# Expert weights in loads of 1 MB into 23 places, and window bounds read between sorting products

## What was changed

A unit is now 1 MB: 64 units in all, eight for an expert, each of them one block in DRAM with 8 KB for each partition, because the host lays `w1` and `w2` out so. Each old place is two, and the space of `x_ext` becomes a 23rd one after its rows have been written out. A stage of a window is one such unit, so that places come free in halves. TensorE reads its nine bounds between the sorting products of batches 2 and 3. The rows are written out after the first window's rows have been copied. The context gets semaphores of its own, and two memsets replace twelve.

```diff
-NSLOT = RING + 1
-UNITS = 4
+HALVES = [(p, h) for p in (0, 2, 1, 3, 4, 5, 7, 6, 8, 9, 10) for h in range(2)]
+NSLOT = len(HALVES) + 1
+UNITS = 8
...
         def weight_room(j):
-            return ring[:, weight_place(j), :] if weight_place(j) < RING else work[:]
+            if j % NSLOT == len(HALVES):
+                return x_ext[:].rearrange("p b n -> p (b n)")[:, 0:2048]
+            p, h = HALVES[j % NSLOT]
+            place = ring[:, p, :] if p < RING else work[:]
+            return place[:, h * 2048:(h + 1) * 2048]
...
             def load_unit(j):
                 e, u = divmod(j, UNITS)
-                place = weight_room(j)
-                if u < 2:
-                    src = w1[e].rearrange("(d p) m -> p d m", p=P)[:, :, u * 1024:(u + 1) * 1024]
-                    dst = place.rearrange("p (d m) -> p d m", d=DCH)
-                else:
-                    src = w2[e].rearrange("(m p) n -> p m n", p=P)[:, (u - 2) * 8:(u - 1) * 8, :]
-                    dst = place.rearrange("p (m n) -> p m n", m=8)
-                sp.dma_start(dst, src).then_inc(place_loaded[weight_place(j)], 16)
+                src = w1[e, u] if u < 4 else w2[e, u - 4]
+                dst = weight_room(j)
+                sp.dma_start(dst, src).then_inc(place_loaded[j % NSLOT], 16)
...
+            after_fill(sp, ("xs", DCH - 1))
+            for b in range(NB):
+                after_read(sp, ("b2", b))
+            sp.wait_ge(xw_ready, 1)
+            for b in range(NB):
+                sp.dma_start(out[b * P:(b + 1) * P, :], x_sb[:, b, :]).then_inc(rows_written, 16)
+            for j in range(len(HALVES) - 6, len(HALVES)):
+                load_unit(j)
+            sp.wait_ge(rows_written, 16 * NB)
+            load_unit(len(HALVES))
             sp.wait_ge(windows_ready, 1)
...
-            one_ahead = UNITS * [stages_done] + CT * [y_summed]
-            for i, s in enumerate(one_ahead):
-                dve.memset(spare[:, i:i + 1], 0.0).then_inc(s, 1)
+            dve.memset(spare[:, 0:1], 0.0).then_inc(stages_done, UNITS)
+            dve.memset(spare[:, 1:2], 0.0).then_inc(y_summed, CT)
...
-            for batches in (range(0, 2), range(2, NB)):
-                for c in range(DCH):
-                    sorting(c, batches)
+            for c in range(DCH):
+                sorting(c, range(0, 2))
+            bounds = []
+            for c in range(DCH):
+                sorting(c, range(2, NB))
+                if c == 0:
+                    pe.wait_ge(windows_ready, 2)
+                for e in range(2 * c, 2 * c + 2 + c // 3):
+                    bounds.append(pe.value_load(win_i[0:1, e:e + 1], min_val=0, max_val=MAXW))
...
-            pe.wait_ge(windows_ready, 2)
-            bounds = [pe.value_load(win_i[0:1, e:e + 1], min_val=0, max_val=MAXW) for e in range(NE + 1)]
...
-                        hidden(e, w, 0, (0, 1, 2, 3))
-                        hidden(e, w, 1, (0, 1))
+                        hidden(e, w, 0, 0)
+                        hidden(e, w, 0, 1)
+                        hidden(e, w, 1, 0)
                         turn_hidden(w, 0, 0)
                         turn_hidden(w, 0, 1)
-                        hidden(e, w, 1, (2, 3))
-                        output(e, w, 0, (0,))
+                        hidden(e, w, 1, 1)
+                        output(e, w, 0, 0)
                         turn_hidden(w, 1, 0)
                         turn_hidden(w, 1, 1)
-                        output(e, w, 0, (1,))
-                        output(e, w, 1, (0, 1))
+                        output(e, w, 0, 1)
+                        output(e, w, 1, 0)
+                        output(e, w, 1, 1)
...
-        "w1": g["L0_ffn_W1"],
+        "w1": g["L0_ffn_W1"].reshape(NE, 2, 2, P, 2, 1024).transpose(0, 4, 1, 3, 2, 5).reshape(NE, 4, P, 2048),
-        "w2": g["L0_ffn_W2"],
+        "w2": g["L0_ffn_W2"].reshape(NE, 2, CT, HC, P, D).transpose(0, 1, 3, 4, 2, 5).reshape(NE, 4, P, 2048),
```

More of the change, by code:

```diff
@@ L303, in perceiver_layer @@
         place_loaded = [sem(f"place{k}_loaded") for k in range(NSLOT)]
+        ctx_loaded = [sem(f"ctx{k}_loaded") for k in range(4)]
         params_loaded, tab_loaded = sem("params_loaded"), sem("tab_loaded")
@@ L343, in perceiver_layer, with weight_loaded @@
         rows_written, prob_ready = sem("rows_written"), sem("prob_ready")
-        def weight_place(j):
-            return (0, 2, 1, 3, 4, 5, 7, 6, 8, 9, 10)[j % NSLOT]
         def weight_room(j):
-            return ring[:, weight_place(j), :] if weight_place(j) < RING else work[:]
-        def weight_count(j):
-            return j // NSLOT + (3 if weight_place(j) < NB else 1)
+            if j % NSLOT == len(HALVES):
[3 more added lines that the diff above has]
+            return place[:, h * 2048:(h + 1) * 2048]
+        def weight_loaded(eng, j):
+            eng.wait_ge(place_loaded[j % NSLOT], 16 * (j // NSLOT + 1))
         def after_fill(eng, what):
@@ L389, in window_row, with first_layer, second_layer @@
                                       skip_runtime_bounds_check_because="windows cover only the tokens there are")
[L391 to L397, removed]
+        def first_layer(e, s, k):
+            return weight_room(UNITS * e + 2 * s + k).rearrange("p (d m) -> p d m", d=2)
+        def second_layer(e, s, c):
+            return weight_room(UNITS * e + 4 + 2 * s + c).rearrange("p (j n) -> p j n", j=CT)
         block = stack.enter_context(nc.Block())
@@ L425, in load_turned @@
                 sp.dma_start(ctx_t[b], ctx_turned[b].rearrange("(c p) n -> p c n", p=P)) \
-                    .then_inc(place_loaded[2 * (b % 2)], 16)
+                    .then_inc(ctx_loaded[2 * (b % 2)], 16)
             def load_context(b):
                 sp.dma_start(ring[:, 2 * (b % 2) + 1, :], ctx[b].rearrange("(p k) c -> p (k c)", p=P)) \
-                    .then_inc(place_loaded[2 * (b % 2) + 1], 16)
+                    .then_inc(ctx_loaded[2 * (b % 2) + 1], 16)
             load_turned(0)
@@ L450, in load_unit @@
                 e, u = divmod(j, UNITS)
-                place = weight_room(j)
-                if u < 2:
-                    src = w1[e].rearrange("(d p) m -> p d m", p=P)[:, :, u * 1024:(u + 1) * 1024]
-                    dst = place.rearrange("p (d m) -> p d m", d=DCH)
-                else:
-                    src = w2[e].rearrange("(m p) n -> p m n", p=P)[:, (u - 2) * 8:(u - 1) * 8, :]
-                    dst = place.rearrange("p (m n) -> p m n", m=8)
-                sp.dma_start(dst, src).then_inc(place_loaded[weight_place(j)], 16)
-            for j in range(NSLOT):
+                src = w1[e, u] if u < 4 else w2[e, u - 4]
+                dst = weight_room(j)
+                sp.dma_start(dst, src).then_inc(place_loaded[j % NSLOT], 16)
+            for j in range(0, len(HALVES) - 6, 2):
                 after_fill(sp, (("s", 2, NQ - 1), ("s", 3, NQ - 1), ("pv", 2), ("pv", 3), ("k1", K1 - 1), ("k1", K1 - 1),
-                                ("k1", K1 - 1), ("k2",), ("xs", DCH - 1), ("xs", DCH - 1),
-                                ("xs", DCH - 1))[j])
-                if j == NB:
+                                ("k1", K1 - 1), ("k2",))[j // 2])
+                if j == 8:
                     for b in range(NB):
                         sp.dma_start(b2_sb[b * TW:b * TW + NE, :], b2).then_inc(b2_loaded, 16)
[L468 to L472, removed]
-                load_unit(j)
+                load_unit(j)
+                load_unit(j + 1)
+            after_fill(sp, ("xs", DCH - 1))
[8 more added lines that the diff above has]
+            load_unit(len(HALVES))
             sp.wait_ge(windows_ready, 1)
@@ L479, in _ @@
                 sp.wait_ge(stages_done, UNITS * last[e] + u + 1)
-                sp.wait_ge(place_loaded[weight_place(j)], 16 * (weight_count(j) - 1))
+                weight_loaded(sp, j - NSLOT)
                 load_unit(j)
@@ L694, in hidden_copied @@
             def hidden_copied(w, s):
-                act.wait_ge(stages_done, UNITS * w + UNITS + 1 + s)
+                act.wait_ge(stages_done, UNITS * w + UNITS + 2 * s + 2)
                 for c in range(HC):
@@ L711, in _ @@
                         first_row = window_row(offset, w - bounds[e])
-                        act.wait_ge(stages_done, UNITS * w + 2)
+                        act.wait_ge(stages_done, UNITS * w + 4)
                         act.activation(xw, xs_t[:, :, bass.ds(first_row, TW)], ACT.Identity).then_inc(xw_ready, 1)
@@ L1283, in scores @@
                 if j == 0:
-                    pe.wait_ge(place_loaded[2 * (b % 2)], 16 * (b // 2 + 1))
+                    pe.wait_ge(ctx_loaded[2 * (b % 2)], 16 * (b // 2 + 1))
                 for c in range(CCH):
@@ L1302, in probs_context @@
                         may_fill(pe, ("pv", b))
-                        pe.wait_ge(place_loaded[2 * (b % 2) + 1], 16 * (b // 2 + 1))
+                        pe.wait_ge(ctx_loaded[2 * (b % 2) + 1], 16 * (b // 2 + 1))
```

(23 more changed lines are left out.)

## The program it belongs to

```python
# cut: x is the layer's running sum, after attention and convolution
logits = x_flat @ w_gate + b_gate                    # x_flat: 512 rows of 512, layer-normed
probs = jax.nn.softmax(logits, axis=-1)
route_p, route_idx = jnp.max(probs, axis=-1), jnp.argmax(probs, axis=-1)
h = jax.nn.relu(jnp.einsum('nd,edm->enm', x_flat, W1) + b1[:, None, :])   # W1: 8 x 512 x 2048
y = jnp.einsum('enm,emd->end', h, W2) + b2[:, None, :]                    # W2: 8 x 2048 x 512
out = y[route_idx, jnp.arange(n)] * route_p[:, None]
x = x + out.reshape(b, t, d)
```

## Where the time went without the edit

| | |
|---|---|
| median of 3 runs (lowest to highest) | 358.07 us (357.04 to 358.45) |
| the profiled execution's own time | 360.29 us |
| its span in the profile | 358.5 us |
| TensorE (PE) busy | 314.0 us, 88% |
| VectorE (DVE) / ScalarE (ACT) / GpSimd (POOL) busy | 63% / 41% / 12% |
| moved by DMA | 92.10 MB, mean 257 GB/s |
| of this weights (L458) | 32 loads of 2 MB, median 17.8 us from issue to landing in `ring` |
| chain that ended last | PE 62%, DMA 19%, DVE 7%, ACT 4%, issue 4% |

### One profiled run, no edit

The page is one execution under the profiler, slowest core; times in us unless marked ns, Lnnn a source line. Parts: engine busy times, 40 slices in busy tenths (PEclk is TensorE's granted clock), DMA queues, the critical chain, the costliest instruction groups (busy, mean ns, idle before and its releaser), DMA issues.

```text
span 358.5 us, 8534 instructions
## 1 busy us (share of the span) xinstructions
PE 314.0 (88%) x3150; PEld 192.6 (54%) x3150; DVE 226.5 (63%) x510; ACT 145.9 (41%) x300; POOL 42.1 (12%) x60
## 2 busy tenths in 40 slices
PE   0999999999999979989299999899999999868750
PEld 0764666666798634566144444565655664325410
DVE  1896795898956647959716566566565655624422
ACT  4969887886702200220213343243333443303210
POOL 1330000000000000100000222111111221101111
PEclk9989899999999999999769999999999999989986
DMA  7999948249844399100497008999926999999930
GB/s 199 387 365 342 421 139 334 90 172 375 318 150 159 104 404 391 47 8 0 128 402 293 7 7 277 403 392 403 391 60 182 406 399 395 403 389 407 387 139 1
DMA packets 34650, 92.10 MB, mean 257 GB/s; under 512 B 2978, under 2 KB 5666, under 8 KB 33091
## 3 DMA queue, kind: packets, MB, share of 16 engines
q1 hardware_dynamic: 31442, 89.59, 65.8%
q0 software_dynamic: 1552, 2.10, 3.6%
q10 hardware_dynamic: 1632, 0.11, 0.3%
HBM read 89.69 MB, written 2.29 MB: 257 GB/s over the span
## 4 chain that ended last, share of the span: by engine, by line
PE 62%; DMA 19%; DVE 7%; ACT 4%; issue 4%; POOL 1%; DVEq 0%; ACTq 0%; POOLq 0%
DMA ring<-in_w 13%; PE bank L1495 12%; PE bank L1523 12%; PE bank L1288 8%; PE bank L1307 8%; DMA out<-small,cols 5%; PE bank L1317 4%; ACT ring L508 3%; PE bank L1508 3%; PE bank L1268 2%; PE bank L1353 2%; PE bank L1296 2%; PE bank L1360 1%; DMA cols<-in_times 1%; PE bank L1331 1%
## 5 line engine op out<-in xcount | busy, mean ns | idle before, releaser
L1495 PE MATMUL bank<-ring,small 128*32 128x256 f32 x1184 | 74.7, 389 | 10.1 <-issue 9.1
L1523 PE MATMUL bank<-ring,hbuf 128*32 128x512 f32 x496 | 62.3, 613 | 11.1 <-DMA ring<-in_w 10.0
L1495 PEld LDWEIGHTS bank<-ring,small 128*32 128x32 f32 x1184 | 45.0, 112 | 36.3 <-issue 21.5
L691 ACT ACTIVATE bank<-bank 32x512 f32<-32x512 f32 x60 | 33.7, 562 | 66.6 <-PE bank L1523 65.6
L1151 DVE TENSOR_TENSOR hbuf<-bank,small 128x128 f32<-128x128 f32 x76 | 21.7, 286 | 40.6 <-PE bank L1508 39.1
L1523 PEld LDWEIGHTS bank<-ring,hbuf 128*32 128x32 f32 x496 | 16.5, 111 | 37.5 <-issue 23.0
L698 ACT ACTIVATE hbuf<-bank 128x128 f32<-128x128 f32 x76 | 16.9, 275 | 43.7 <-PE bank L1495 43.7
L1168 DVE SCALAR_TENSOR_TENSOR tab<-bank,small,tab 32x512 f32<-32x512 f32 x40 | 29.6, 739 | 5.3 <-DVE tab L1162 0.2
L1288 PE MATMUL bank<-ring 128*128 128x512 f32 x64 | 31.0, 616 | 0.0
L1162 DVE TENSOR_SCALAR tab<-bank,small 32x512 f32<-32x512 f32 x20 | 14.8, 739 | 25.4 <-PE bank L1523 23.0
L1307 PE MATMUL bank<-ring 128*128 128x256 f32 x128 | 28.4, 379 | 0.0
(11 more groups left out here) (199 smaller groups left out, 437.3 us busy)
## 6 DMA issues: line engine op xcount, KB each, us to landing
ring<-in_w SPq DMA_DIRECT2D x30, 2048.0 KB, 17.8
ring<-in_ctx_turned SPq DMA_DIRECT2D x4, 2048.0 KB, 17.4
ring<-in_ctx SPq DMA_DIRECT2D x4, 2048.0 KB, 12.5
work<-in_w SPq DMA_DIRECT2D x2, 2048.0 KB, 17.1
ring<-in_wq_t SPq DMA_DIRECT2D x4, 256.0 KB, 7.0
x_ext<-in_x SPq DMA_DIRECT2D x4, 256.0 KB, 7.2
x_ext<-in_bv POOLq DMA_DIRECT2D x4, 256.0 KB, 12.4
out<-x_ext SPq DMA_DIRECT2D x4, 256.0 KB, 3.2
```

Source lines behind the costliest of these rows:

```text
L691: act.activation(bank[0:TW, PART_BANK[k - 1], :], bank[k * TW:(k + 1) * TW, Y_BANK, :], ACT.Identity) \
L1495: ins = pe.matmul(bank[j * TW:(j + 1) * TW, H_BANK[s], 0:HN], xw[:, d, :], first_layer(e, s)[:, d, j * HN:(j + 1) * HN], start=d == 0, sto ...
L1523: ins = pe.matmul(bank[j * TW:(j + 1) * TW, Y_BANK, :], h_t[s][:, c, j, :], second_layer(e, s)[:, HC * j + c, :], start=s == 0 and c == 0, ...
```

## Expected

From the sort on, TensorE and then the weight loads were taken to bound the kernel; 4.5 + 2 + 2.7 + 0.8 + 3 + 1.6 = 14.6 us gained, so 343.5 us, 337 to 351 in 8 of 10 cases.

## Measured

Faster: a run takes 3.8% less time than it did.

The changed kernel took 343.87 us (median of 4 runs, 342.46 to 346.32) against 357.65 us before: a ratio of 0.962, 95% interval 0.956 to 0.968. Timed once more it took 342.92 us against 359.4: 0.955, interval 0.951 to 0.960. The profiled execution took 344.29 us, with a span of 342.2 us. (One correction to the text on the change: two memsets replace eight, not twelve; VectorE's instructions fall from 510 to 504.)

A forecast was written before the change was run, and what follows sets the result against it.

The forecast's parts named there:

- one place more: In the stretch where loads set the pace: one more place takes 1.05 MB out, 2.7 us less.
- The gap in front: Between sort and first expert matmul: 5.53 us of issue for nine register loads mostly hides between sorting products, 4.5 us gained.
- The clock of the first window: First 48 expert matmuls, 5.30 us against 2.59 later: a shorter gap probably keeps the clock, 2 of 2.7 us counted.
- The front as a whole: From the sort to 271 us: 6.5 us gained from gap and clock, TensorE running without waiting after the first matmuls.
- It arrives in full: At the hand-over from TensorE to the weight loads: the 6.5 us gained in front arrive in full.
- The last stretch: From 274 us, loads setting the pace, to TensorE's last chunks: place, grain and rows together save 8.1 us.
- The finer grain: Last stretch: half places come free 0.8 us sooner; after the last load one chunk in place of two, 1.6 us.
- The rows of 8 KB: Where loads set the pace: 8 KB rows bring half to all of the gain from 388 to 418 GB/s, 3 us.
- The way to slower: Reads delay sorting products by 5.53 us and a fixed price per load cuts the rate: about 362 us, chance 0.03.

## Looking back

### Why the prediction was right

The prediction was 343.5 us, and 343.87 and 342.92 us were measured against 357.65 and 359.4 before. The main cause stands in two parts. TensorE no longer stands still for nine register reads ahead of the first expert matmul: from the first sorting product to that matmul 16.05 us became 10.74, and with the bounds alone moved the kernel took 351.0 us. And the last stretch, where the weight loads set the pace (from the first window behind the expert with many windows to the last matmul), fell from 70.8 to 62.7 us, by longer rows, one place more and a finer grain; with all of the change but the moved bounds the kernel took 350.9 us.

- **The gap in front: forecast 4.5 us, measured 5.3.** The reads were to hide between the sorting products, with 1 us given back because the copies of the sorted rows would come later. That step was wrong, to the change's favour: the holes did stretch the sort by about 1.1 us (from 7.8 to 8.9), but the copies ended 10.53 us behind the first product before and 10.56 after, since before VectorE had begun the last of them 1.2 us behind the products. The last three reads hide behind these copies, and the issue time ahead of the first matmul fell from 5.53 to 0.18 us.
- **The clock of the first window: forecast 2 us, real but not reliable.** The first 48 matmuls took 5.30 us before and 2.80 in the profile after, as against 2.59 later on: at a granted clock of 0.51 the lower level (1.2 GHz), at 1.00 the higher one (2.4 GHz). With the late reads kept and TensorE given small matmuls between them, the 48 took 2.80 us in the one profile taken, so the idle engine was the cause there. But a second profile of the same changed kernel shows 4.48 us behind the same gap. Over all the profiles with early reads it was 2.80 us in six and 4.4 to 4.5 in four, and with late reads and an idle engine 4.8 to 5.3: the shorter gap helps, and doesn't make sure of it. The Trainium skill, page "TensorE: Matmul & The Clock Gate", section "What's actually happening", says that the number of slow matmuls at its start differs from run to run of one kernel. Here two profiles of one kernel differ in the same way behind a gap.
- **The front as a whole: forecast 6.5 us, measured 6.6, in part by luck.** The front runs from the first sorting product to the first window behind the expert with many windows (113.5 us before, 106.9 after). The prediction had TensorE run through it without waiting, but there is a hole in the first window of that expert. Where the first 48 matmuls gained 2.5 us, that hole grew from 1.40 to 2.05 us and the other windows lost a little; in the second profile they gained 0.8, the hole shrank to 1.09, and the front came out at 107.0.
- **It arrives in full.** The step was that the places are held by one expert with many windows until TensorE is through with it, so an earlier start is an earlier last stretch. With the bounds moved alone the last stretch kept its length (71.1 us against 70.8) and the kernel gained about 8 us; with the bounds read late again in the changed kernel it lost 7 to 8.
- **The last stretch: forecast 8.1 us, measured 8.1.** Its parts: one place more was put at 2.7 us, and without it the stretch is 2.4 us longer. The finer grain was put at 0.8 us at its start and 1.6 at its end, together 2.4, and with places used in pairs the stretch is 2.0 us longer (at the end alone the last piece of work fell from 3.20 to 1.94 us, 1.3 less where 1.6 was put). The rows of 8 KB were put at 3 us as half to all of the way from 388 to the 418 GB/s of the context loads. That 388 was a mean which takes in the ends of the stretch; inside it the rate before was 398. It rose all of the way, to 417 GB/s, which was worth 3.7 us alone in the old kernel and 4.0 in the changed one.
- **The way to slower didn't come.** It needed the reads to hold up the sort by their whole 5.53 us, where 1.1 was measured, and a price for each load that took the rate to 340 GB/s, which no run of this kind showed. The changed kernel moved 417 GB/s, and with each load of 1 MB cut in two by columns, to rows of 4 KB, it was still 401 GB/s. The Trainium skill, page "HBM Reference", section "Specifications (TRN2)", puts a core that streams alone at about 425 GB/s, bounded by its DMA engines; the 417 to 419 GB/s of the long rows agree. Rows longer than 8 KB were not tried.

What binds now: with the last expert's loads left out the kernel took 337.35 us, so some 5 us are still the loads'. The rest of the last stretch is TensorE's work and its waits for VectorE, of which that execution shows one of 2.26 us.

### What to carry to other kernels

Cut the time at the points where the limit passes from one engine to another, price each part of a change in the stretch where it acts, and ask of each hand-over whether a gain ahead of it arrives behind it: here it did, since the places came free by TensorE's progress. Nine register reads on TensorE's own queue were 5.5 us of idle time here, so put such reads where the engine would wait anyway or has work queued; and lay out weights that are streamed so that each partition gets one long run (398 GB/s became 417 with rows of 8 KB in place of 4 and 2).

### What the runs showed that was not expected

- The same bytes in loads that write 64 partitions each moved at 227 GB/s where loads to 128 partitions moved at 417, with all 16 DMA engines busy in both, and the kernel went from 344 to 425 us. Cutting a load by partitions is not the same as cutting it by columns (401 GB/s).
- The first 48 expert matmuls took 2.80 us in one profile of the changed kernel and 4.48 in another, behind the same 10.7 us, and these two executions took 344.29 and 344.26 us: a clock seen in one profile is no sure gain.
- In the first window of the expert with many windows TensorE stood still for 0.7 to 4.1 us, and in all 14 profiles it went on 1.4 to 1.8 us after a transfer of 16 KB on a queue of kind "instruction" had landed. A wait for the loop's code is the likely reason; no run tested it.
